# A two-layer graph attention and expert network: the first attention's residual addition on VectorE, two placing operations later

## The chip, the cores and the metric

The kernel runs on one core of a Trainium2 chip. The metric is the device time of one execution in microseconds (us). The engines are named TensorE (PE), VectorE (DVE), ScalarE (ACT), GpSimd (POOL) and SyncE (SP), with the short names as the profile prints them.

## The reference, cut to what matters

x is 128 graphs of 128 nodes with 128 features, in float32; adj is a 128x128 mask shared by all graphs.

```python
def _L0_gnn_ref(x, adj, W, a):          # first attention, one head
    h = jnp.matmul(x, W)
    e = leaky_relu(s1[:, :, None] + s2[:, None, :])      # s1, s2: h times the two halves of a
    attention = softmax(where(adj > 0, e, NEG_BIG))
    return jax.nn.elu(jnp.matmul(attention, h))

x = x + _L0_gnn_ref(_layernorm(x), adj, ...)   # first attention
x = x + _L0_ffn_ref(_layernorm(x), ...)        # 8 experts, 2 per row, ReLU; weights of the two sum to 1
x = x + _L1_gnn_ref(_layernorm(x), adj, ...)   # second attention, 4 heads
x = x + _L1_ffn_ref(_layernorm(x), ...)        # 8 experts, 2 per row, GELU
```

## The kernel before

Each of the two layers (`l` = 0 and 1) has an attention stage and an expert stage. All of x stands in SBUF in the tile `X`, 128 partitions by 128 graphs by 133 elements: 128 features, then mean, variance, two expert weights and the row's number.

**Attention stage.** The work goes by groups of four graphs (`QG`), 32 groups (`NQ`). Every engine runs the same loop over steps t, and does in step t its part for several groups at once, each part with its own lag: a software pipeline. The order on each engine is written out by hand in a function `step`; semaphores join the engines. In step t of the first attention, ScalarE scales the rows of group t; TensorE transposes and projects group t-1 and computes its scores. VectorE takes the scores' row maxima (`maxima`, L960), makes the leaky ReLU (`leaky`, L978), scales the mixed result of group t-4 (`weigh`, L992, tile `hp`) and computes, once ScalarE has made `ex` = exp(hp - 1), `mn` = max(min(ex, 1), hp) (`elu`, L1024). Because `hsb`, the projection, is copied with 1 added and the softmax weights sum to 1, `hp` is h' + 1 and `mn` is elu(h') + 1. GpSimd then adds `mn` to the rows of X (`add_elu`, L429; 128x512 elements), and raises `resid_done`. The surplus 1 is taken back by -2.0 on the second-linear bias `b2_all` of layer 0 (L1258; the second attention adds the other 1).

`resid_done` is waited for by VectorE's second `row_stats` (`row_stats(t, 1)`, group t-5, L929: four `bn_stats`), by TensorE's `transposes2` (L618, group t-5) and by VectorE's `elu` two groups later, which overwrites `mn`.

**Choosing experts.** It goes by batches of two groups, so by pairs of steps. VectorE's `first(t, 0..7)` and `second(t, 0..6)` (L1046 to L1088) find the two best experts of each row in small operations; `second(t, 1)` is L1077. They run in odd steps (the last two of `second` in the even step after). From `pc`, the one-hot choice, TensorE's `ranks` (L643, L645) counts rows per expert pair in PSUM. In the even step VectorE's `place(t, 0..4)` (L1124 to L1139) turns the counts into slots: `place(t, 0)`, L1124, reads PSUM; `place(t, 1)`, L1128, updates `base`; `place(t, 4)` writes `idx_rows` and raises `slots_done`. `weights(t, 3)` is L1111. GpSimd then issues 8 indirect DMAs (L461), one for each graph of the batch, four in each of two steps, which scatter the rows to DRAM by expert pair.

**Expert stage.** It loads 155 tiles of 128 rows in order of expert pair. It starts once all 128 scatters have landed.

GpSimd's queue in step t of the first attention is: `add_elu` of group t-4, then four scatters. VectorE's is the `step` in the diff below.

Of the kernel before, what the change touches and what calls it, by code (L numbers as in the profile page):

```python
# [34 lines left out]
P = 128  # L35
# [17 lines left out]
def build_program(nc, x, adj, gnn_w, gnn_a, gate_w, gate_b, w1, b1, w2, b2, consts, out):  # L53
# [20 lines left out]
    with ExitStack() as ctx:  # L74
# [159 lines left out]
        def there(t, lag, n):  # L234

            return not isinstance(t, int) or 0 <= t - lag < n
# [5 lines left out]
        def wait(eng, s, value):  # L242

            if not isinstance(value, int) or value > 0:
                eng.wait_ge(s, value)
# [126 lines left out]
        def _(pool):  # L372
# [49 lines left out]
                pool.tensor_tensor(xn[q % 2][:, :, :], rows[:, :, 0:P], each(rows[:, :, P + 1], P),  # L422
                                   ALU.mult).then_inc(xn_ready, 1)

            def add_elu(l, q):

                rows = X[:, QG * q:QG * q + QG, 0:P]
                pool.wait_ge(elu_done, l * NQ + q + 1)
                pool.tensor_tensor(rows, rows, mn[q % 2][:, :].rearrange("p (g d) -> p g d", g=QG),  # L429
                                   ALU.add).then_inc(resid_done, 1)  # L430

# [13 lines left out]

            for l in range(2):
                for t in range(-1, NQ + 8 + 2 * l):
                    q = t - 4 - 2 * l
                    if 0 <= q < NQ:
                        add_elu(l, q)  # L450
                    if l and 0 <= t - 2 < NQ:
                        split_sums(t - 2)
                    if l and 0 <= t < NQ:
                        scale_rows(t)
                    if l and of_step(l, t):
                        deviations(l, t)
                    b, part = divmod(t - 8 - 2 * l, BQ)
                    if 0 <= b < NR:
                        pool.wait_ge(slots_done, l * NR + b + 1)
                        for n in range(RG * b + QG * part, RG * b + QG * part + QG):  # L460
                            pool.indirect_dma_start(rows_dram,  # L461
                                                    bass.IndirectOffsetOnAxis(ap=idx_rows[l][:, n:n + 1], axis=0),
                                                    X[:, n, :], None).then_inc(scattered, 16)

                pool.wait_ge(table_done, l + 1)
                if l == 0:

                    for pick, c in ((pick_i, 0), (pick_j, HEADS[1])):
                        pool.memset(pick[:, :, :, :], 0.0).then_inc(consts_pool, 1)
                        for k in range(3):  # L470
                            pool.wait_ge(consts_pool, 5 + 4 * (c > 0) + k)
                            pool.affine_select(out=pick[:, :, :, :], in_=pick[:, :, :, :], compare_op=ALU.not_equal,
                                               fill=1.0, base=-(2 * HEADS[1] * k + c), channel_multiplier=1,
                                               pattern=[[-(P // QG), QG], [-1, HEADS[1]], [0, P]]
                                               ).then_inc(consts_pool, 1)
                result = (out if l else between).rearrange("g p d -> (g p) d")

                def store_rows(t, j, b):


                    if there(t, 0, NT):
                        pool_held(yo_done, NT * l + t + 1)
                        pool.indirect_dma_start(result, bass.IndirectOffsetOnAxis(  # L483
                            ap=xs[j][:, ROW - 1:ROW].bitcast(U32), axis=0), yo[j % 4][:, :], None,
                            bounds_check=NG * P - 1, oob_is_err=False).then_inc(y_out[j % 4], 16)

                tile_steps(pool, store_rows, 0)
# [398 lines left out]
        def _(dve):  # L886
# [29 lines left out]
            for l in range(2):  # L916
# [100 lines left out]
                def elu(t, j):  # L1017

                    if not there(t, 4, NQ):
                        return  # L1020
                    k = j % 2
                    dve.wait_ge(ex_done, l * NQ + t - 3)
                    wait(dve, resid_done, l * NQ + t - 5)
                    dve.scalar_tensor_tensor(mn[k][:, :], ex[k][:, :], 1.0, hp[k][:, :], ALU.min,  # L1024
                                             ALU.max).then_inc(elu_done, 1)

                def take_logits(t):
                    if not there(t, 6 + 2 * l, NQ):
# [113 lines left out]
                def step(t, j, B):  # L1142
                    if l == 0:
# [3 lines left out]
                        weigh(t, j)  # L1147
                        first(t, 0)
                        negated_leaky_max(t, j, 0)
                        place(t, 0)  # L1150
                        row_stats(t, 1)
                        first(t, 1)
                        place(t, 1)
                        row_stats(t, 0)
                        first(t, 2)
                        weights(t, 0)
                        row_moments(t)
                        first(t, 3)
# [11 lines left out]
                        weights(t, 2)  # L1170
                        second(t, 0)
                        second(t, 1)
                        weights(t, 3)
                        for n in range(2, 5):
                            second(t, n)
# [79 lines left out]
                V.tensor_tensor(tvals[:, :, 0], tvals[:, :, 0], tstart[:, :], ALU.add).then_inc(tvals_done, 1)  # L1255
                if l == 0:
                    V.wait_ge(b2_in, 16)
                    V.tensor_scalar(b2_all[:, :, :], b2_all[:, :, :], -2.0, None, ALU.add).then_inc(b2_less, 1)  # L1258
                V.wait_ge(tableT_done, l + 1)
                V.tensor_copy(row_table[:, :], bank[0][0:1, 0:TB]).then_inc(rows_tabled, 1)  # L1260
                V.tensor_copy(pair_table[:, :, 0], bank[1][0:1, 0:TB])
# [88 lines left out]
```

## Time and profile before

| | |
|---|---|
| median of 3 runs | 1410.43 us (1409.03 to 1411.78) |
| profiled execution | 1417.33 us, span 1415.5 us |
| TensorE busy | 1238.0 us, 87% |
| VectorE busy | 1221.2 us, 86% |
| ScalarE busy | 975.5 us, 69% |
| GpSimd busy | 824.4 us, 58% |

The span is the profiled execution from its first to its last instruction. The first attention lies between about 30 and 320 us, the first expert stage up to about 680, the second attention up to about 1105, and the second expert stage behind it. A row of the timeline gives the start in us, the time of the instruction (or of `xN` consecutive ones of a line) in us, the engine, the line, the operation, the tiles it writes and reads and their shapes, and in brackets the idle time of the engine before it and what ended that. Instructions of VectorE are pipelined: the next may start some tens of ns before the one before ends. A row of busy time by stretch gives start and end, the length, then for PE, PEld (weight load), DVE, ACT and POOL the busy us with the number of instructions, then TensorE's granted clock (1.00 is full speed), the share of the DMA engines and GB/s.

### The profile page before, as it was taken

The page shows a single profiled execution, that of the slowest core. Times are in us where ns is not written, and L with a number is a line of the kernel's source. Part 1 is how long each engine was busy: PE and PEld are TensorE (multiplying, and loading weights), DVE is VectorE, ACT ScalarE, POOL GpSimd, SP SyncE. Part 2 cuts the span into 40 slices and gives each one's busy share as a digit, 9 for nine tenths or more (in the row PEclk, how much of TensorE's full clock was granted, in tenths as well). Part 3 has the DMA queues.
Part 4 walks back from the last instruction along what each step waited for, and adds up shares of the span by engine and source line. Part 5 has one row for each costly group of instructions (what it writes and reads, how often), then busy time and mean ns, then how long its engine had stood idle before and what let it go on. Part 6 is the DMA issues. An engine that isn't in the chain of part 4 may idle for free. (4 is left out here: it accounts for less than half of the span.)

```text
span 1415.5 us, 37499 instructions
## 1 busy us (share of the span) xinstructions
PE 1238.0 (87%) x10370; PEld 1146.5 (81%) x10418; DVE 1221.2 (86%) x4839; ACT 975.5 (69%) x3172; POOL 824.4 (58%) x864
## 2 busy tenths in 40 slices
PE   4888888825999999986999999999983699999997
PEld 3777777725999999985888788887882699999997
DVE  2799999957999999975899889999975599999997
ACT  3887778603666666655988888888960366666665
POOL 0156666676555555554548767877766355555554
PEclk9999999856999999997999899999975799999999
DMA  6911111111222222219200000000001122222221
GB/s 186 189 33 32 33 36 34 38 45 37 73 68 67 73 67 72 65 37 252 63 1 25 25 17 25 25 23 23 23 26 37 50 65 66 73 68 70 72 71 34
DMA packets 114407, 82.03 MB, mean 58 GB/s; under 512 B 23239, under 2 KB 105691, under 8 KB 114208
## 3 DMA queue, kind: packets, MB, share of 16 engines
q1 hardware_dynamic: 96096, 45.38, 13.2%
q0 software_dynamic: 18112, 34.27, 7.3%
q8 instruction: 92, 1.51, 0.5%
q14 instruction: 107, 0.88, 0.2%
HBM read 43.44 MB, written 39.66 MB: 59 GB/s over the span
## 5 line engine op out<-in xcount | busy, mean ns | idle before, releaser
L879 ACT ACTIVATE hh<-bank,wst 128x128 f32<-128x128 f32 x1240 | 353.7, 368 | 185.6 <-PE bank L706 185.6
L706 PE MATMUL bank<-xsT,wst 128*128 128x128 f32 x2480 | 331.6, 278 | 0.0
L718 PE MATMUL bank<-experts,hh 128*128 x2480 | 329.5, 276 | 1.1 <-ACT hh L879 1.1
L461 POOL DMA_INDIRECT rows_by_pair<-X,idx_rows x256 | 251.1, 981 | 98.3 <-issue 70.6
L706 PEld LDWEIGHTS bank<-xsT,wst 128*128 128x128 f32 x2480 | 305.4, 194 | 0.0
L718 PEld LDWEIGHTS bank<-experts,hh 128*128 128x128 f32 x2480 | 303.7, 193 | 1.4 <-issue 1.4
L483 POOL DMA_INDIRECT out_dram<-yo,xs x155 | 160.8, 1037 | 146.2 <-issue 80.7
L483 POOL DMA_INDIRECT between_blocks<-yo,xs x155 | 162.2, 1046 | 137.4 <-DVE yo L1301 73.3
L780 ACT ACTIVATE ps<-es,negm 128x128 f32<-128x128 f32 x512 | 164.0, 407 | 0.0
L1281 DVE COPY wst<-experts 128x258 f32 x620 | 155.5, 293 | 0.6
L1278 DVE TENSOR_SCALAR xsn<-xs 128x128 f32<-128x128 f32 x310 | 111.2, 359 | 49.6 <-DMA xs<-rows_by_pair 31.2
L429 POOL TENSOR_TENSOR X<-X,mn 128x512 f32<-128x512 f32 x64 | 76.1, 1189 | 114.8 <-DVE mn L1024 114.2
L605 PE MATMUL bank<-hs,pT 128*128 128x33 f32 x1024 | 135.5, 278 | 0.0
L873 ACT ACTIVATE xsT<-bank 128x128 f32<-128x128 f32 x310 | 90.8, 293 | 62.4 <-PE bank L700 62.3
L960 DVE TENSOR_REDUCE nmx<-bank 128x4 f32<-128x512 f32 x160 | 108.3, 677 | 26.7 <-PE bank L562 17.9
L605 PEld LDWEIGHTS bank<-hs,pT 128*128 128x128 f32 x1024 | 129.8, 199 | 0.6 <-issue 0.6
L1293 DVE SCALAR_TENSOR_TENSOR ya<-bank,xs,xb 128x128 f32<-128x128 f32 x310 | 107.6, 347 | 20.7 <-PE bank L718 6.2
L767 ACT ACTIVATE rel<-bank 128x512 f32<-128x512 f32 x160 | 96.6, 604 | 41.0 <-DVE nmx L960 40.7
L700 PE MATMUL bank<-ident,xsn 128*128 128x128 f32 x310 | 86.2, 278 | 42.9 <-DVE xsn L1278 42.7
L929 DVE BATCH_NORM_STATS2 st<-X 128x6 f32<-128x128 f32 x512 | 110.1, 276 | 14.7 <-POOL X L429 8.8
L978 DVE SCALAR_TENSOR_TENSOR es<-bank,rel 128x512 f32<-128x512 f32 x160 | 109.3, 683 | 15.1 <-ACT rel L767 14.8
L582 PE MATMUL bank<-ident,ps 128*128 128x128 f32 x640 | 104.0, 287 | 12.5 <-ACT ps L777 9.3
(150 smaller groups left out, 2410.1 us busy)
## 6 DMA issues: line engine op xcount, KB each, us to landing
xs<-rows_by_pair SPq DMA_DIRECT2D x310, 66.5 KB
X<-in_x_dram SPq DMA_DIRECT2D x32, 256.0 KB, 4.0
X<-between_blocks SPq DMA_DIRECT2D x32, 256.0 KB, 4.0
experts<-in_L_ffn_W_dram SPq DMA_DIRECT2D x32, 128.0 KB, 2.6
rows_by_pair<-X,idx_rows POOLq DMA_INDIRECT x256, 2.3
between_blocks<-yo,xs POOLq DMA_INDIRECT x155
out_dram<-yo,xs POOLq DMA_INDIRECT x155
rows_by_pair<-no_row SPq DMA_DIRECT2D x1, 1862.0 KB, 15.3
```

The costliest lines, as they stand in the source:

```text
L461: pool.indirect_dma_start(rows_dram, bass.IndirectOffsetOnAxis(ap=idx_rows[l][:, n:n + 1], axis=0), X[:, n, :], None).then_inc(scattered, 16)
L483: pool.indirect_dma_start(result, bass.IndirectOffsetOnAxis(ap=xs[j][:, ROW - 1:ROW].bitcast(U32), axis=0), yo[j % 4][:, :], None, bounds_ ...
L605: mm = pe.matmul(O_[u // 2][:, c:c + hs + 1], p_i, hs1[ph][:, u * H + i, :], start=True, stop=True)
L706: mm = pe.matmul(HH_[k][:, c * P:(c + 1) * P], wst[k][:, c // 2, (c % 2) * P:(c % 2 + 1) * P], xsT[k % 2][:, :], start=True, stop=True)
L718: mm = pe.matmul(y, hh[k % 2][:, 2 * e + c, :], w2_c.rearrange("p a d -> p (a d)"), start=(c == 0), stop=(c == 1))
L780: ins = act.activation(p_i, e_i, ACT.Exp, bias=negm[u][:, i:i + 1])
L879: ins = act.activation(hh[k % 2][:, c, :], HH_[k][:, c * P:(c + 1) * P], func, bias=wst[k][:, c // 2, HID + c % 2:HID + c % 2 + 1])
L929: ins = dve.bn_stats(st[t % RQ][:, i, g, :], graph(q, g, 0, P))
L960: dve.tensor_reduce(nmx[k][:, :], E_[k][:, :].rearrange("p (b c) -> p b c", b=4), AX_X, ALU.max, negate=True).then_inc(max_done, 1)
L978: dve.scalar_tensor_tensor(es[k][:, :], E_[k][:, :], ALPHA, rel[k][:, :], ALU.mult, ALU.add).then_inc(e_done, 1)
L1278: dve.tensor_scalar(xsn[j % 4][:, :], xs[j][:, 0:P], xs[j][:, P:P + 1], xs[j][:, P + 1:P + 2], ALU.subtract, ALU.mult).then_inc(xsn_done, 1)
L1281: copied = dve.tensor_copy(wst[j % 4][:, e, :], experts[:, bass.ds(pair[e], 1), 0:SECOND].rearrange("p a c -> p (a c)"))
```

## The change

In the first attention the addition to X goes from GpSimd to VectorE: a new function `residual` runs one `scalar_tensor_tensor`, X = (mn + (-1)) + X, after `elu` in the same step, behind `second(t, 1)`. GpSimd keeps `add_elu` in the second attention alone. `elu` loses its wait on `resid_done` in the first attention. With the surplus 1 gone, `b2_all` gets -1.0 in place of -2.0. `place(t, 0)` goes behind `row_stats(t, 1)`, and `place(t, 1)` behind `row_stats(t, 0)`. The second attention keeps its order.

```diff
--- before.py
+++ after.py
@@ -422,10 +422,10 @@
                 pool.tensor_tensor(xn[q % 2][:, :, :], rows[:, :, 0:P], each(rows[:, :, P + 1], P),
                                    ALU.mult).then_inc(xn_ready, 1)
 
-            def add_elu(l, q):
+            def add_elu(q):
 
                 rows = X[:, QG * q:QG * q + QG, 0:P]
-                pool.wait_ge(elu_done, l * NQ + q + 1)
+                pool.wait_ge(elu_done, NQ + q + 1)
                 pool.tensor_tensor(rows, rows, mn[q % 2][:, :].rearrange("p (g d) -> p g d", g=QG),
                                    ALU.add).then_inc(resid_done, 1)
 
@@ -445,9 +445,8 @@
 
             for l in range(2):
                 for t in range(-1, NQ + 8 + 2 * l):
-                    q = t - 4 - 2 * l
-                    if 0 <= q < NQ:
-                        add_elu(l, q)
+                    if l and 0 <= t - 6 < NQ:
+                        add_elu(t - 6)
                     if l and 0 <= t - 2 < NQ:
                         split_sums(t - 2)
                     if l and 0 <= t < NQ:
@@ -1020,9 +1019,18 @@
                         return
                     k = j % 2
                     dve.wait_ge(ex_done, l * NQ + t - 3)
-                    wait(dve, resid_done, l * NQ + t - 5)
+                    if l:
+                        wait(dve, resid_done, NQ + t - 5)
                     dve.scalar_tensor_tensor(mn[k][:, :], ex[k][:, :], 1.0, hp[k][:, :], ALU.min,
                                              ALU.max).then_inc(elu_done, 1)
+
+                def residual(t, j):
+
+                    if not there(t, 4, NQ):
+                        return
+                    dve.wait_ge(elu_done, t - 3)
+                    dve.scalar_tensor_tensor(xcols(t - 4, 0, P), mn[j % 2][:, :].rearrange("p (g d) -> p g d", g=QG),
+                                             -1.0, xcols(t - 4, 0, P), ALU.add, ALU.add).then_inc(resid_done, 1)
 
                 def take_logits(t):
                     if not there(t, 6 + 2 * l, NQ):
@@ -1147,12 +1155,12 @@
                         weigh(t, j)
                         first(t, 0)
                         negated_leaky_max(t, j, 0)
-                        place(t, 0)
                         row_stats(t, 1)
                         first(t, 1)
-                        place(t, 1)
+                        place(t, 0)
                         row_stats(t, 0)
                         first(t, 2)
+                        place(t, 1)
                         weights(t, 0)
                         row_moments(t)
                         first(t, 3)
@@ -1170,6 +1178,7 @@
                         weights(t, 2)
                         second(t, 0)
                         second(t, 1)
+                        residual(t, j)
                         weights(t, 3)
                         for n in range(2, 5):
                             second(t, n)
@@ -1255,7 +1264,7 @@
                 V.tensor_tensor(tvals[:, :, 0], tvals[:, :, 0], tstart[:, :], ALU.add).then_inc(tvals_done, 1)
                 if l == 0:
                     V.wait_ge(b2_in, 16)
-                    V.tensor_scalar(b2_all[:, :, :], b2_all[:, :, :], -2.0, None, ALU.add).then_inc(b2_less, 1)
+                    V.tensor_scalar(b2_all[:, :, :], b2_all[:, :, :], -1.0, None, ALU.add).then_inc(b2_less, 1)
                 V.wait_ge(tableT_done, l + 1)
                 V.tensor_copy(row_table[:, :], bank[0][0:1, 0:TB]).then_inc(rows_tabled, 1)
                 V.tensor_copy(pair_table[:, :, 0], bank[1][0:1, 0:TB])
```

## Rows read from the trace of the kernel before

**Rows 1.** Busy time by stretch: start and end, length, each engine, clock, DMA.
```profile
120.00:160.00 40.00, 35.00 (x250) 30.39 (x249) 37.65 (x170) 30.98 (x101) 22.95 (x23) 0.91 0.10 32
```
**Rows 2.** Timeline, VectorE around the ranks: start, us, engine, line, operation, count, idle before.
```profile
151.61 0.39 DVE L1124 TENSOR_TENSOR slm<-bank,base 128x224 f32<-128x224 f32 x1 [0.73 <-PE bank L645]
...
151.92 0.86 DVE L929 BATCH_NORM_STATS2 st<-X 128x6 f32<-128x128 f32 x4
...
201.18 0.39 DVE L1124 TENSOR_TENSOR slm<-bank,base 128x224 f32<-128x224 f32 x1 [0.23 <-PE bank L645]
```
**Rows 3.** Timeline, ScalarE and TensorE in the first attention.
```profile
144.36 0.60 ACT L755 ACTIVATE hsb<-bank 128x512 f32<-128x512 f32 x1 [0.21 <-PE bank L535]
...
146.28 0.40 ACT L777 ACTIVATE ps<-es,negm 128x128 f32<-128x128 f32 x1 [0.32 <-DVE es L978]
...
150.37 0.37 PE L643 MATMUL bank<-pc,lower 128*128 128x252 bf16 x1 [0.50 <-DVE lg L1033]
...
154.48 0.60 ACT L755 ACTIVATE hsb<-bank 128x512 f32<-128x512 f32 x1 [2.73 <-PE bank L535]
...
155.75 0.40 ACT L777 ACTIVATE ps<-es,negm 128x128 f32<-128x128 f32 x1
```
**Rows 4.** Timeline, GpSimd's addition and VectorE beside it.
```profile
139.62 1.18 POOL L429 TENSOR_TENSOR X<-X,mn 128x512 f32<-128x512 f32 x1 [2.94 <-DVE mn L1024]
...
139.65 1.18 DVE L1111 TENSOR_TENSOR X<-num,den 128x16 f32<-128x16 f32 x1
...
147.32 1.18 POOL L429 TENSOR_TENSOR X<-X,mn 128x512 f32<-128x512 f32 x1 [1.14 <-DVE mn L1024]
...
147.40 1.18 DVE L1077 TENSOR_TENSOR eq<-eq,cst 128x64 f32<-128x64 f32 x1
```
**Rows 5.** Timeline, L1077 and L1111 with no addition running.
```profile
300.08 0.22 DVE L1077 TENSOR_TENSOR eq<-eq,cst 128x64 f32<-128x64 f32 x1
...
304.30 0.18 DVE L1111 TENSOR_TENSOR X<-num,den 128x16 f32<-128x16 f32 x1
```
**Rows 6.** Timeline, L1024 at the first loaded pair, two in a row, the last ones.
```profile
64.14 0.68 DVE L1024 SCALAR_TENSOR_TENSOR mn<-ex,hp 128x512 f32<-128x512 f32 x1
...
129.77 0.68 DVE L1024 SCALAR_TENSOR_TENSOR mn<-ex,hp 128x512 f32<-128x512 f32 x1
...
146.55 0.68 DVE L1024 SCALAR_TENSOR_TENSOR mn<-ex,hp 128x512 f32<-128x512 f32 x1
...
261.33 0.68 DVE L1024 SCALAR_TENSOR_TENSOR mn<-ex,hp 128x512 f32<-128x512 f32 x1
...
275.62 0.68 DVE L1024 SCALAR_TENSOR_TENSOR mn<-ex,hp 128x512 f32<-128x512 f32 x1
```
**Rows 7.** Timeline, the instruction after L1024 at 146.55.
```profile
147.15 0.22 DVE L1075 TENSOR_TENSOR eq<-l,lm 128x64 f32<-128x64 f32 x1
```
**Rows 8.** Timeline, the mix of the first attention at either clock.
```profile
151.41 2.05 PE L602 MATMUL bank<-hsb,pT 128*128 128x128 f32 x8
...
200.99 1.14 PE L602 MATMUL bank<-hsb,pT 128*128 128x128 f32 x8
```
**Rows 9.** Busy time by stretch of 1.2 us, columns as in rows 1.
```profile
117.20:118.40 1.20, 1.20 (x10) 1.19 (x9) 0.47 (x4) 1.20 (x3) 0.90 (x2) 0.50 0.22 70
```
**Rows 10.** Timeline, GpSimd at the end of the first attention.
```profile
285.06 0.98 POOL L461 DMA_INDIRECT rows_by_pair<-X,idx_rows  x1 [0.59 <-DVE idx_rows L1139]
...
289.93 1.18 POOL L429 TENSOR_TENSOR X<-X,mn 128x512 f32<-128x512 f32 x1
...
296.55 0.97 POOL L461 DMA_INDIRECT rows_by_pair<-X,idx_rows  x1 [0.30 <-DVE idx_rows L1139]
```
**Rows 11.** Timeline, VectorE in the first steps.
```profile
51.67 0.69 DVE L960 TENSOR_REDUCE nmx<-bank 128x4 f32<-128x512 f32 x1 [1.83 <-PE bank L562]
```
**Rows 12.** Timeline, a scatter of GpSimd and a VectorE operation during it.
```profile
145.22 0.96 POOL L461 DMA_INDIRECT rows_by_pair<-X,idx_rows  x1 [0.30 <-issue]
...
145.42 0.23 DVE L1059 TENSOR_TENSOR oh<-eq,c 128x64 f32<-128x64 f32 x1
```

## The prediction

> **What bounds the kernel now.** The table of busy time by stretch comes first. In the middle of the first attention (120 to 160 us) VectorE is busy 37.65 of 40 us, and TensorE, ScalarE and GpSimd less [rows 1]. That is a share; whether VectorE sets the pace has to be seen in order of time. The instructions of one pair of steps show two things. VectorE goes from one operation to the next with a single printed wait per pair, 0.73 us, or 0.23 us where TensorE's clock stayed up [rows 2]. TensorE and ScalarE wait for VectorE once each per pair: ScalarE 0.32 us for `es`, TensorE 0.50 us for `lg` [rows 3]. So VectorE leads, and the two others are close behind it.
>
> Part of VectorE's busy time is not work. The `tensor_tensor` on 64 elements (L1077) and the one on 16 elements (L1111) take 1.18 us each whenever GpSimd's residual addition (L429, 1.18 us) starts just before them: 139.62 and 139.65, 147.32 and 147.40 [rows 4]. Without such a neighbour the same two lines take 0.22 and 0.18 us [rows 5]. The work repeats in pairs of steps (a batch is two groups of four graphs), with L1077 in the odd step and L1111 in the even one. `elu` at L1024 starts 12 loaded pairs between 64.14 and 261.33 us, which gives (261.33 - 64.14) / 12 = 16.43 us for a pair; the last pair, without loads of x, takes 275.62 - 261.33 = 14.29 us [rows 6].
>
> **What goes.** GpSimd's 32 additions of the first attention go, and with them the two blocked operations of a pair: 1.18 - 0.22 = 0.96 us at L1077 and 1.18 - 0.18 = 1.00 us at L1111, together 1.96 us a pair on the engine that leads [rows 4, 5]. GpSimd's own time is worth nothing in the middle, as it has 8 scatters per pair to issue and idles otherwise. In the tail it is worth something, see below.
>
> **What comes.** VectorE gets one `scalar_tensor_tensor` of 128x512 f32 per step, all operands in SBUF. Its nearest row is L1024, the same operation and size: 0.68 us, and the next instruction starts 147.15 - 146.55 = 0.60 us after it [rows 6, 7]. The operand X has rows 133 elements apart, which no row of this operation shows; GpSimd's addition reads the same rows but is another engine. I take 0.60 us in the even step. In the odd step it follows `second(t, 1)`, and `second(t, 2)` has to wait for that one anyway. The dependent ones stand 147.40 - 147.15 = 0.25 us apart [rows 4, 7], and about 0.12 to 0.14 us of this is waiting that the new operation fills (estimate), so I take 0.46 us. Sum 1.06 us a pair; the bounds are 0.92 (both filled so) and 1.36 (both at the whole 0.68). Its wait for `elu_done` costs nothing, as one or two small operations stand between. Behind the waiting instruction are `weights(t, 3)` or `second(t, 2)`; their readers (the scatters, the ranks) are counted in what follows. Where no batch is due, in the first steps, some 0.1 us is exposed, in time in which VectorE idles anyway.
>
> **What moves.** `place(t, 0)` reads what TensorE's ranks leave in PSUM, and VectorE waits 0.73 us for them in a pair whose ranks run at the low clock, 0.23 us otherwise [rows 2]. Now the four `bn_stats` of `row_stats(t, 1)` come first; they take 0.86 us [rows 2], about 0.77 to the next start, so the wait goes, or 0.05 us stays. These statistics no longer wait for GpSimd: VectorE itself wrote the rows a step ago. `place(t, 1)` comes after `row_stats(t, 0)`. Nothing between these and `row_moments` was added, so ScalarE gets the moments no later. TensorE's `logits` waits for `place(t, 1)`, but comes behind mix (2.05 us at the low clock, [rows 8]), project, transposes and scores, so it gains nothing and loses nothing. No DMA is issued by the moved instructions; x loads of SP don't wait for them. The removed wait of `elu` on the residual of two steps before cost nothing, and the -1.0 in place of -2.0 on b2 is the same instruction.
>
> **VectorE's pair afterwards.** From a low-clock pair, 16.78 us (129.77 to 146.55, [rows 6]): 16.78 - 0.73 - 1.96 + 1.06 = 15.15 us. A pair that waited 0.23 us is 0.50 us shorter and gives the same, 15.15.
>
> **What is late next.** TensorE and ScalarE have a loop of their own: ScalarE's `hsb` copy, exponentials, scaled rows, TensorE's transposes, ranks, mix, projection, and `hsb` again. Its slack in the pair shown is what it waited for VectorE. From `hsb` (144.36) to the first exponential (146.28) it took 1.92 us in the odd step, and 155.75 - 154.48 = 1.27 us in the even one, where it waited for nothing: 0.65 us. The ranks waited 0.50 us more for `lg` [rows 3]. So this loop alone needs 16.78 - 0.65 - 0.50 = 15.63 us at the low clock, which is longer than VectorE's 15.15. At the full clock the mix alone is 2.05 - 1.14 = 0.91 us shorter [rows 8], so the loop is at most 14.7 us, and VectorE leads. The granted clock is 0.50 in a stretch of a few us in most pairs (here around 117 us, half of full speed, 1.2 GHz) [rows 9]; its place drifts against the pair. TensorE idles less after the change, since the 0.50 us wait before the ranks and part of the one for exponentials go, which should make the drops no more frequent. I take 15.4 us, about the middle of 15.15 and 15.63.
>
> **The sum**, against the profiled execution's own 1417.33 us:
> - 12 loaded pairs x (16.43 - 15.4) = 12.4 us.
> - The last full pair: 14.29 us with the same stalls in it, 1.96 - 1.06 + 0.2 = 1.1, taken as 1.0.
> - From 275.62 to the slots of the next batch (284.6): one L1077, one L1111 and one wait of 0.75 us: 1.96 + 0.7 - 1.06 = 1.6, taken as 1.5.
> - The tail is a queue of GpSimd's scatters. The batch that starts at 285.06 has an addition in its middle (289.93, 1.18 us), and the next batch starts at 296.55, 0.30 us after the last scatter [rows 10]. Without the addition 8 scatters of 0.97 + 0.30 = 1.27 us take 10.2 where the batch took 11.49: 1.3 us. VectorE's slots for the next batch come just in time there; it loses a stall and a wait of its own in this stretch, so it isn't late.
> - The first steps: VectorE idles 1.83 us for scores [rows 11], so the new operation hides, and no L1077 or L1111 is there to be freed: 0. If that cover were gone, it would cost 0.6 us each in three steps.
>
> Sum 16.2 us, all of which moves the rest of the kernel forward, as the expert stage starts once the last scatter has landed. The profiled execution would take 1401.1 us. It stands 6.9 us above the median of the runs, 1410.43, which I carry over unchanged: 1410.4 - 16.2 = 1394.2 us.
>
> **A rule against the trace.** During a scatter (145.22, 0.96 us) VectorE's `tensor_tensor` with two SBUF operands (145.42) takes its usual 0.23 us [rows 12]. The Trainium skill, GPSIMD Engine Reference, Specifications, says that GpSimd's SBUF interfaces are shared with VectorE and contend with VectorE instructions that have two SBUF inputs. Taken broadly, this would make the new operation stall beside scatters; SBUF — State Buffer, "SBUF: two separate sides", narrows it to a GpSimd operation that reads SBUF, with an exclusive lock for the whole instruction. The row on the scatter fits the narrow form, for small operations.
>
> **Rivals.**
> - *VectorE alone leads, at 15.15 us a pair*: 12 x 1.28 + 3.8 = 19.2 us, 1391.2 us. For it: the loop at full clock has 0.45 us or more of room. Against it: most pairs have a drop. Chance 0.22.
> - *The loop of TensorE and ScalarE leads in every pair, at 15.63 us*: 12 x 0.80 + 3.8 = 13.4 us, 1397.0 us. Chance 0.18. With one more wait somewhere in it, such as the ranks behind a late `lg`, up to 1402: chance 0.06.
> - *Nothing to speak of* (within 0.2%, 2.8 us): a loop that I don't see holds the pair at 16.2 us or more. Against it are the waits on VectorE on both sides. Chance 0.05. That the stalls stay, because the scatters cause them and not the addition, belongs here; against it is that L1077 and L1111 end with the addition each time.
> - *Slower*: the scatters lock out the two large operations. Before, `elu` at L1024 hardly ever ran beside a scatter, as the addition that waited for it held the queue; afterwards the 8 scatters run for 10.2 us on end, over the next `elu` and its residual. If each then waits out a scatter (0.97 us), a pair takes 15.15 + 1.94 = 17.1 us, and with 12 pairs 0.66 us longer the time is 1410.4 + 7.9 = 1418 us; the edges give back nothing, as they pay the same. It turns slower from 0.64 us per large operation on. Only rows of small operations speak against it. Chance 0.04.
>
> **How the numbers follow.** The middle case has 0.45. The range reaches from the VectorE case with an operation at 0.92 a pair (12 x 0.14 = 1.7 us less, 1389.5) to the late loop, cut at 1401. It leaves out 0.05, 0.04 and most of 0.06, and some of the spread of the runs, which is 1.4 us to each side. About 0.2%, 2.8 us, is what a measurement of this kernel can tell from no change. Faster 0.91, same 0.05, slower 0.04.
>
> **What would show it.** After the change L1077 should take 0.22 us and L1111 0.18 us in every step; the new line 0.68 us, x32, with no idle before it; the wait at L1124 near 0 in the middle; pairs of 15.15 to 15.6 us, with VectorE idling a little for scores or `lg` in pairs that have a clock drop; and the last scatter some 16 us earlier. The forecast is wrong if the new operation is longer than 0.68 us, if the scatters stretch it, or if TensorE's clock is down for longer.

## The result and the profile after

The changed kernel takes 1387.33 us (median of 4, 1386.83 to 1388.38) against 1409.79 us before: a ratio of 0.9838, 95% interval 0.9813 to 0.9863. That is 22.5 us less where 16.2 were forecast, and 2.2 us under the low end of the forecast range.

The stage that was changed can be followed in the two traces. It ends with the first load of sorted rows. The queue of SyncE, before and after (start in us, length, engine, line, issues):

```profile
321.79 4.37 SPq L365 DMA_DIRECT2D xs<-rows_by_pair  x8
```
```profile
300.44 42.89 SPq L365 DMA_DIRECT2D xs<-rows_by_pair  x19
```

So the first attention gave 321.79 - 300.44 = 21.35 us of the 22.5. (The two profiled executions, 1417.33 and 1386.83 us, are further apart than the medians; the second attention, whose code is the same, took 469.1 us in one and 458.7 in the other, at a mean granted clock of 0.89 and 0.92.) Piece by piece, with L1024 as the mark (it has the same line number in both kernels; before in [rows 6, 10]):

| piece | before | after | less | forecast |
|---|---|---|---|---|
| up to the first loaded pair | 64.14 | 63.88 | 0.26 | 0 |
| 12 loaded pairs | 197.19 | 179.89 | 17.30 | 12.4 |
| last full pair | 14.29 | 13.53 | 0.76 | 1.0 |
| on to the next batch's scatters | 9.44 | 7.85 | 1.59 | 1.5 |
| that batch's 8 scatters | 11.49 | 10.18 | 1.31 | 1.3 |
| rest to the first load | 25.24 | 25.11 | 0.13 | 0 |

A loaded pair takes 14.99 us on average where it took 16.43: nine take 14.94 or 14.95, two with a clock drop 15.66 and 15.68, and the last of the twelve 14.04. This is VectorE in one pair after the change; the rows answer to [rows 2, 4, 6, 7]:

```profile
138.62 0.68 DVE L1024 SCALAR_TENSOR_TENSOR mn<-ex,hp 128x512 f32<-128x512 f32 x1
139.22 0.22 DVE L1083 TENSOR_TENSOR eq<-l,lm 128x64 f32<-128x64 f32 x1
139.47 0.22 DVE L1085 TENSOR_TENSOR eq<-eq,cst 128x64 f32<-128x64 f32 x1
139.61 0.68 DVE L1032 SCALAR_TENSOR_TENSOR X<-mn,X 128x512 f32<-128x512 f32 x1
140.21 0.21 DVE L1087 TENSOR_REDUCE c<-eq 128x8 f32<-128x64 f32 x1
...
142.33 0.15 DVE L968 SCALAR_TENSOR_TENSOR negm<-nmx 128x4 f32<-128x4 f32 x1
142.40 0.86 DVE L928 BATCH_NORM_STATS2 st<-X 128x6 f32<-128x128 f32 x4
143.18 0.37 DVE L1132 TENSOR_TENSOR slm<-bank,base 128x224 f32<-128x224 f32 x1
143.47 0.87 DVE L928 BATCH_NORM_STATS2 st<-X 128x6 f32<-128x128 f32 x4
...
144.96 0.36 DVE L1140 TENSOR_TENSOR slm<-slm,pc 128x224 f32<-128x224 f32 x1
...
146.95 0.17 DVE L1116 TENSOR_TENSOR num<-is_first,EX 128x16 f32<-128x16 f32 x1
147.07 0.69 DVE L1032 SCALAR_TENSOR_TENSOR X<-mn,X 128x512 f32<-128x512 f32 x1
147.68 0.17 DVE L1119 TENSOR_TENSOR X<-num,den 128x16 f32<-128x16 f32 x1
```

L1085 is the old L1077 and takes 0.22 us; L1119 is the old L1111 and takes 0.17; the new operation (L1032) takes 0.68; the placing operation (L1132) has no wait in brackets any more.

The second thing that changed is TensorE's clock. Busy time by stretch over the 12 loaded pairs, columns as in [rows 1], the kernel before and then the changed one:

```profile
64.14:261.33 197.19, 172.98 (x1237) 150.87 (x1236) 187.16 (x833) 154.85 (x492) 117.25 (x116) 0.92 0.11 36
```
```profile
63.88:243.77 179.89, 163.12 (x1237) 141.56 (x1236) 175.09 (x857) 153.98 (x493) 91.72 (x92) 0.98 0.13 40
```

The same 1237 matmuls run at a mean granted clock of 0.98 instead of 0.92. Counted in steps of 1 us, 9 stretches at half speed are left as 2.

### The profile page after: what moved, and what is told of

Its sections match the earlier page's. It is cut to its first block and busy times, and to the rows that moved or that the text cites. A ratio compares the mean times of both kernels' runs of the same rounds, so it can differ in the third digit from the quotient of the medians.

```text
span 1385.0 us, 37469 instructions
## 1 busy us (share of the span) xinstructions
PE 1216.0 (88%) x10370; PEld 1126.1 (81%) x10418; DVE 1208.5 (87%) x4871; ACT 973.7 (70%) x3172; POOL 789.2 (57%) x832
## 5 line engine op out<-in xcount | busy, mean ns | idle before, releaser
L959 DVE TENSOR_REDUCE nmx<-bank 128x4 f32<-128x512 f32 x160 | 108.2, 676 | 23.9 <-PE bank L561 16.3
L604 PEld LDWEIGHTS bank<-hs,pT 128*128 128x128 f32 x1024 | 127.0, 195 | 0.6 <-issue 0.6
L977 DVE SCALAR_TENSOR_TENSOR es<-bank,rel 128x512 f32<-128x512 f32 x160 | 109.2, 682 | 16.5 <-ACT rel L766 16.2
L1306 DVE SCALAR_TENSOR_TENSOR xb<-b_all,xs,xb_lo 128x128 f32<-128x128 f32 x310 | 107.7, 347 | 1.7 <-DVE xb_lo L1293 0.3
```

Source lines behind the costliest of these rows:

```text
L604: mm = pe.matmul(O_[u // 2][:, c:c + hs + 1], p_i, hs1[ph][:, u * H + i, :], start=True, stop=True)
L959: dve.tensor_reduce(nmx[k][:, :], E_[k][:, :].rearrange("p (b c) -> p b c", b=4), AX_X, ALU.max, negate=True).then_inc(max_done, 1)
L977: dve.scalar_tensor_tensor(es[k][:, :], E_[k][:, :], ALPHA, rel[k][:, :], ALU.mult, ALU.add).then_inc(e_done, 1)
```

## The experiments

The times are medians; the ratios are to the kernel before on the same chip. Pair, drops and the stage's end are each read from one profiled execution. "Drops" are stretches at half speed in the 12 loaded pairs, read from busy time in steps of 1 us.

| run | us | ratio, interval | pair, us | drops | stage ends |
|---|---|---|---|---|---|
| changed kernel, again | 1389.7 | 0.9855 (0.9829 to 0.9881) | 15.05 | 3 | 301.2 |
| residual only | 1398.1 | 0.9910 (0.9882 to 0.9938) | 15.73 | 8 | 313.7 |
| residual only, again | 1396.7 | single | 15.69 | 7 | 311.1 |
| placing only | 1402.5 | 0.9958 (0.9932 to 0.9983) | 15.85 | 4 | 314.6 |
| before, again | 1408.0 | single | 16.45 | 9 | 322.6 |
| residual twice | 1405.9 | 0.9963 (0.9937 to 0.9989) | 16.21 | 4 | 319.7 |
| short residual | 1376.6 | 0.9759 (0.9721 to 0.9797) | 14.04 | 0 | 287.9 |
| idle addition | 1421.4 | 1.0081 (1.0058 to 1.0104) | 17.14 | 6 | 332.0 |
| idle memset | 1390.2 | 0.9861 (0.9800 to 0.9922) | 15.15 | 4 | 304.5 |
| delay in even steps | 1395.0 | 0.9895 (0.9843 to 0.9948) | 15.43 | 6 | 308.3 |
| delay in odd steps | 1395.0 | 0.9895 (0.9844 to 0.9947) | 15.51 | 5 | 307.7 |
| late mn | 1386.4 | 0.9833 (0.9777 to 0.9889) | 14.12 | 0 | 293.8 |
| late mn, again | 1378.4 | 0.9787 (0.9759 to 0.9814) | 14.11 | 0 | 292.4 |
| both attentions | 1379.3 | 0.9775 (0.9750 to 0.9801) | 15.05 | 3 | 301.8 |
| late mn, second attention on VectorE | 1373.1 | 0.9741 (0.9719 to 0.9763) | 14.11 | 0 | 292.7 |

### The changed kernel again

> The changed kernel once more, beside the others on one chip. 1387 us; the first attention ends (the first load of sorted rows) near 300.4 us, pairs of 14.94 us with 1 to 4 of them longer by 0.7 us, and the stages behind it vary by up to 10 us with TensorE's clock, not with this change.

Measured: 1389.7 us, the stage ends at 301.2 us, three pairs of 15.67 us and the others at 14.95. It is the neighbour on the same chip for the runs below called late mn, again, and both attentions.

### The two parts apart

The residual without the moved placing operations, as a diff against the changed kernel:

```diff
+                        place(t, 0)
                         row_stats(t, 1)
                         first(t, 1)
-                        place(t, 0)
+                        place(t, 1)
                         row_stats(t, 0)
                         first(t, 2)
-                        place(t, 1)
```

> The change without the moved placing operations. Theory (VectorE leads; the wait for the ranks is on its path): a pair of steps takes 14.94 + 0.38 = 15.3 us while TensorE's clock stays up and 15.8 us where it drops, so 12 pairs cost 4.6 to 10 us more than with the whole change: 1392 to 1397 us. Rival (the move is worth nothing, the ranks are ready by then anyway once the stalls are gone): 1387 us, no wait at the first placing operation.

Measured: 1398.1 us, 10.8 more than the changed kernel and 1 us above the range expected. VectorE waits for the ranks again, longest here:

```profile
163.81 0.39 DVE L1132 TENSOR_TENSOR slm<-bank,base 128x224 f32<-128x224 f32 x1 [1.15 <-PE bank L644]
```

Pairs are 15.32 to 15.40 us with the clock up, and 15.7 to 16.3 with a drop, longer than the 15.8 expected, where the wait is up to 1.15 us. The rival without a wait falls.

The moved placing operations without the residual, against the kernel before (the same lines the other way round):

> The kernel before with the two placing operations moved and nothing else. Theory: L1077 and L1111 keep their 1.18 us, the wait for the ranks goes, a pair takes 16.78 - 0.88 = 15.9 us, 12 pairs save 6.4 us: 1403 us. Rival (all of the gain is from the stalls): 1410 us.

Measured: 1402.5 us, and pairs of 15.90 to 15.96 us:

```profile
160.95 1.18 DVE L1077 TENSOR_TENSOR eq<-eq,cst 128x64 f32<-128x64 f32 x1
165.14 0.37 DVE L1124 TENSOR_TENSOR slm<-bank,base 128x224 f32<-128x224 f32 x1
```

The stall stands, the wait is gone. The move alone ends the stage at 314.6 and so saves 7.2 us of it, the residual alone 8.1 (313.7) to 10.7 us (311.1), both 21.35. The parts give more together than one by one, by 3.5 to 6 us.

### Who leads, and what the new operation costs

Twice the new operation, the first time into a spare tile:

```diff
+                    dve.scalar_tensor_tensor(spare[:, :, :], mn[j % 2][:, :].rearrange("p (g d) -> p g d", g=QG),
+                                             -1.0, xcols(t - 4, 0, P), ALU.add, ALU.add)
                     dve.scalar_tensor_tensor(xcols(t - 4, 0, P), mn[j % 2][:, :].rearrange("p (g d) -> p g d", g=QG),
```

> The changed kernel with the new VectorE operation done twice (the first time into a spare tile). Theory (VectorE leads everywhere): 0.60 us more a step, a pair takes 14.94 + 1.20 = 16.1 us, 32 steps less the first three cost 17 us: 1404 us. On the clock: if TensorE's clock drops because it idles behind VectorE, the drops come back (10 stretches in the first attention of the kernel before, 3 in the changed one); if they came with GpSimd's addition, 3 stay 3. Rival (TensorE and ScalarE lead): under 8 us more.

Measured: 1405.9 us, pairs of 16.14 to 16.20 us where no drop is long: 1.2 us for two operations, VectorE leads. The drops come back only in part, 4 of them (one is twice as long as the others, 6.4 us), though this pair is nearly as long as the old one.

The same with `xcols(t - 4, 0, 8)` in place of `xcols(t - 4, 0, P)` (and the first 8 columns of mn). This kernel leaves out the addition for the other 120 of the 128 columns, so its output is not the reference's, and it serves for its time alone:

> The changed kernel with the new VectorE operation over 8 of the 128 columns only, so most of the residual is left out in the first attention; its place and its waits stay. Theory (VectorE leads at 14.94 us): a pair gets up to 2 x 0.5 us shorter and stops at the loop of TensorE and ScalarE, 14.2 to 14.3 us at the full clock: 12 x 0.7 = 8 us less, first attention ends near 292 us. Rival (the loop leads already, as my prediction half assumed): under 2 us.

Measured: 1376.6 us, pairs of 14.10 to 14.13 us, no drop, and the stage ends at 287.9 us where 292 was expected. Together with the double one this brackets the operation: 14.12, 14.94, 16.15 us. The loop of TensorE and ScalarE is no longer than 14.12 us at the full clock, and the trace shows that it sets this pace. TensorE's and ScalarE's listed waits are on each other, none on VectorE. VectorE has no wait in brackets, but the distances from one start to the next do show some. The ranks and the placing operation that reads them:

```profile
137.10 0.86 DVE L928 BATCH_NORM_STATS2 st<-X 128x6 f32<-128x128 f32 x4
137.33 0.60 PE L644 MATMUL bank<-pc,onesb 128*128 128x224 bf16 x8
137.97 0.39 DVE L1132 TENSOR_TENSOR slm<-bank,base 128x224 f32<-128x224 f32 x1
```

The placing operation starts 0.87 us after the statistics ahead of it, in place of 0.78 in the changed kernel (142.40 to 143.18), and right behind the last of the ranks (137.93). Another 0.04 us stands between L959 and L1041, which reads TensorE's logits (0.62 in place of 0.58), and 0.02 behind the placing operation. The short operation itself saves 0.48 + 0.50 us of a pair, which would give 14.94 - 0.98 = 13.96 us; with these 0.15 us of waiting it is 14.11, the 14.12 measured.

### What makes the long operations long

GpSimd adds two spare tiles into a third, at the old place of its addition:

```diff
+                    if l == 0 and 0 <= t - 4 < NQ:
+                        pool.wait_ge(elu_done, t - 3)
+                        wait(pool, spared, t - 4)
+                        pool.tensor_tensor(spare[2][:, :], spare[0][:, :], spare[1][:, :], ALU.add).then_inc(spared, 1)
```

> The changed kernel, and GpSimd does an addition of the same size at its old place in the first attention (two spare tiles into a third), for which nobody waits; the output stays the reference's. Theory (a clash of the two engines over SBUF, not a wait for the result): L1085 and L1119 (the old L1077 and L1111) or the new operation beside them take up to 1.2 us again, 1.0 to 2.0 us more a pair, 15.9 to 16.9 us, 1400 to 1415 us. Rival (the long operations waited for something of the residual itself): 1387 us, both lines at 0.2 us.

Measured: 1421.4 us, slower than the kernel before and 6 us above the range expected. VectorE, then GpSimd, in one pair:

```profile
142.72 0.69 DVE L1039 SCALAR_TENSOR_TENSOR X<-mn,X 128x512 f32<-128x512 f32 x1
143.34 1.24 DVE L1126 TENSOR_TENSOR X<-num,den 128x16 f32<-128x16 f32 x1
...
151.15 1.27 DVE L1092 TENSOR_TENSOR eq<-eq,cst 128x64 f32<-128x64 f32 x1
152.34 0.68 DVE L1039 SCALAR_TENSOR_TENSOR X<-mn,X 128x512 f32<-128x512 f32 x1
```
```profile
142.78 1.77 POOL L456 TENSOR_TENSOR spare<-spare 128x512 f32<-128x512 f32 x1 [2.14 <-DVE mn L1031]
...
151.07 1.27 POOL L456 TENSOR_TENSOR spare<-spare 128x512 f32<-128x512 f32 x1 [1.12 <-DVE mn L1031]
```

Nobody waits for this addition and it shares no data with anyone; L1092 (the old L1077) takes 1.27 us and L1126 (the old L1111) 1.24 us all the same, and end with it. So it is a clash of the engines over SBUF. It works both ways: where VectorE's large operation starts first (142.72), GpSimd's takes 1.77 us in place of 1.18. The pair is 17.06 to 17.08 us where no drop is long, and the two stalls account for it: 14.94 + 1.05 + 1.07 = 17.06.

The same with a memset of 128x1024, in place of the addition:

```diff
-                        pool.tensor_tensor(spare[2][:, :], spare[0][:, :], spare[1][:, :], ALU.add).then_inc(spared, 1)
+                        pool.memset(spare[:, :], 0.0).then_inc(spared, 1)
```

> The changed kernel, and GpSimd does a memset of 128x1024 f32 into a spare tile at the place of its old addition; nobody waits for it. Theory (the clash is over reads of SBUF): no VectorE operation gets longer, pairs of 14.94 us, 1387 us. Rival (any GpSimd operation on SBUF blocks VectorE's operations with two SBUF inputs): as with the idle addition, 1400 us or more.

Measured: 1390.2 us. GpSimd, then VectorE:

```profile
139.14 0.95 POOL L454 MEMSET spare<- 128x1024 f32 x1 [1.16 <-DVE mn L1029]
```
```profile
139.25 0.23 DVE L1090 TENSOR_TENSOR eq<-eq,cst 128x64 f32<-128x64 f32 x1
139.39 0.68 DVE L1037 SCALAR_TENSOR_TENSOR X<-mn,X 128x512 f32<-128x512 f32 x1
```

This operation of GpSimd, which only writes, blocks nobody; it takes 0.95 to 0.97 us in all 32 steps. Pairs are 14.95 to 15.00 us, apart from three with a drop. The pair of runs agrees with the Trainium skill, SBUF — State Buffer, "SBUF: two separate sides": between a VectorE operation with two SBUF inputs and a GpSimd operation that reads SBUF the first takes the ports for its whole duration.

### Which step the clock minds

One more VectorE operation of 0.42 us ahead of the leaky ReLU, in even steps or in odd ones:

```diff
+                        if t % 2 == 0 and 8 <= t < NQ:
+                            dve.scalar_tensor_tensor(spare[:, :], hp[j % 2][:, 0:2 * P], 1.0, hp[j % 2][:, 0:2 * P], ALU.mult,
+                                                     ALU.add)
                         leaky(t, j, 0)
```

> The changed kernel with one more VectorE operation (128x256 f32, about 0.4 us, into a spare tile) ahead of the leaky ReLU in even steps, those that place. Pairs of 14.94 + 0.33 = 15.3 us, 4 us more: 1391 us. On TensorE's clock: theory P (the drops come of a wait of TensorE for the exponentials in the even step, just ahead of its 0.6 us wait for the scaled rows) has 7 to 10 stretches at the low clock in the 12 loaded pairs; theory S (they go with TensorE's idle time in sum) has 3 to 5, the same as with the delay in odd steps.

> The same extra VectorE operation, but in odd steps. VectorE's pairs are 15.3 us as well, 1391 us. Theory P (it matters in which step TensorE waits): 2 to 3 stretches at the low clock, as in the changed kernel. Theory S (the sum of idle time matters): as many as with the delay in even steps.

Measured: 1395.0 us both, pairs of 15.28 us with the clock up in both, 6 and 5 drops. 4 us more than expected, as the drops came back. By one profile each the step in which VectorE is late makes no difference, so theory P, which had 7 to 10 and 2 to 3 drops, falls. Theory S hardly stands either: placing only has a pair of 15.9 us and 4 drops, residual only 15.3 us and 8.

Second profiles of the two kernels with the old order of the placing operations:

> The kernel before once more, for a second profile. If the number of stretches at TensorE's low clock goes with the order of the placing operations and the stalls, there are 8 to 10 in the 12 loaded pairs again (9 in the first profile) and pairs of 16.3 and 16.8 us; if the 9 were chance, anything from 2 on.

> The change without the moved placing operations, once more, for a second profile. If the old order of the placing operations brings the drops, 7 to 9 in the 12 loaded pairs (8 in the first profile; 2 and 3 in the two profiles of the whole change); if chance, 2 to 4 may come.

Measured: 9 and 7 drops, as in the first profiles (9 and 8). With the new order the nine kernels that keep `elu` in its place have 0 to 6. In the four kernels that have two profiles the numbers come again, so they belong to the kernel. The old order goes with more drops, but the new one alone doesn't keep the clock up: the six of the idle addition last 6.4 to 6.8 us each, where nearly all others last 3.0 to 3.4, and the mean granted clock over its 12 pairs is 0.90, below the 0.92 of the kernel before. What step of TensorE's work brings a drop, and how the order acts on it, is open.

### Moving mn instead of the addition

The stall needs a VectorE operation with two SBUF inputs beside the addition. So the addition can stay on GpSimd if `elu` comes last in VectorE's step, ahead of a reciprocal, the maxima and the scaling, which have one SBUF input at most. Against placing only:

```diff
                         first(t, 7)
-                        elu(t, j)
                         weights(t, 2)
...
                         place(t, 4)
+                        elu(t, j)
```

> The addition stays on GpSimd, the placing operations are moved as in the change, and in the first attention the operation that makes mn goes to the end of VectorE's step, so that GpSimd's 1.2 us fall on operations of VectorE that read PSUM or have one input (reciprocal, maxima, scaling). Theory (the stall is a clash between GpSimd's addition and VectorE operations with two SBUF inputs): L1077 0.22 us and L1111 0.18 us with no new operation on VectorE; VectorE's pair is 14.94 - 1.01 = 13.9 us, and the loop of TensorE and ScalarE leads with about 14.3 us (14.94 less 0.25 and 0.39 us that ScalarE still waits in a pair); 12 x 0.64 - 1.3 us in GpSimd's queue at the end: 1381 us. Rival (any VectorE operation stalls, or the late addition makes the statistics wait): the 1.2 us are found again at L960, L992 or L929, and the time is 1387 us or more.

> The addition on GpSimd and mn at the end of VectorE's step, once more and with more rounds, to compare with the changed kernel on the same chip. In the first look its first attention ended 6.7 us earlier (293.8 against 300.4), but the second attention took 6.7 us longer, at a lower clock of TensorE. Theory (that was chance): 1380 to 1383 us, 4 to 7 us under the changed kernel. Rival (the later stages start at another phase of the clock every time and give it back): the same as the changed kernel within 2 us.

VectorE and then GpSimd in the first of the two runs:

```profile
157.77 0.69 DVE L1024 SCALAR_TENSOR_TENSOR mn<-ex,hp 128x512 f32<-128x512 f32 x1
158.38 0.17 DVE L985 RECIPROCAL rinv<-rowsum 128x4 f32<-128x4 f32 x1
158.47 0.66 DVE L960 TENSOR_REDUCE nmx<-bank 128x4 f32<-128x512 f32 x1
159.04 0.18 DVE L1033 TENSOR_TENSOR lg<-bank,X 128x32 f32<-128x32 f32 x1
159.14 0.68 DVE L992 TENSOR_TENSOR hp<-bank,rinv 128x512 f32<-128x512 f32 x1
```
```profile
158.55 1.18 POOL L429 TENSOR_TENSOR X<-X,mn 128x512 f32<-128x512 f32 x1 [0.28 <-DVE mn L1024]
```

None of the four that follow L1024 is stretched. The pair is 14.17 us, 0.24 more than the 13.93 that the work alone would give: 0.11 of it between L1063 and L1075, which depend on each other and which L1024 no longer separates, the rest in hundredths. The stage ends at 293.8 and 292.4 us against 300.4 and 301.2. In total the first run only equals the changed kernel, 1386.4 us; the second, on one chip with the changed kernel, is 11.2 us faster, 1378.4 against 1389.7. Most of the difference lies in the second attention, whose code is the same: 465.4 and 458.8 us. The profiled execution of the kernel before was late there too (first row), its second profile not. The stretch goes from the second attention's first load of x to the first load of the second expert stage:

```profile
637.30:1106.40 469.10, 399.33 (x3430) 344.61 (x3478) 395.81 (x1525) 356.85 (x945) 319.95 (x359) 0.89 0.15 44
```
```profile
638.90:1097.80 458.90, 388.40 (x3430) 334.65 (x3478) 395.86 (x1525) 355.63 (x945) 320.32 (x359) 0.92 0.15 44
```

With a granted clock of 0.89 in place of 0.92 it takes 10 us more. That is why the profiled execution before, 1417.33 us, stood above the median, and why the stage's end tells more here than a total.

### The same exchange in the second attention

The changed kernel, with `residual` after `second(t, 3)` in the second attention too, no `add_elu`, and b2 left as it is:

> The changed kernel, and the second attention's addition goes to VectorE too (minus 1 there as well, so b2 keeps its values). In the second attention GpSimd's addition falls beside operations that read PSUM, so no stall is there to be freed, and VectorE is busy 93% there. Theory (the exchange pays by the stall it frees): 32 x 0.6 = 19 us of new work where VectorE leads most of the time, 10 to 19 us slower than the changed kernel: 1397 to 1406 us. Rival (taking the addition off GpSimd is what helps, by whatever way): 1380 us or less.

Measured: 1379.3 us, faster by 10.4 us than the changed kernel beside it, and by 8.0 us than its first runs. The theory fell, and with it its premise. Groups of lines of VectorE from 700 to 1030 us, the changed kernel first and then this one (line, shapes, count, busy, mean ns, idle):

```profile
L968 DVE SCALAR_TENSOR_TENSOR negm<-nmx 128x4 f32<-128x4 f32 x103 | 21.7, 211 | 0.0
...
L1069 DVE SCALAR_TENSOR_TENSOR l<-oh,lm 128x64 f32<-128x64 f32 x14 | 12.8, 912 | 0.0
```
```profile
L1030 DVE SCALAR_TENSOR_TENSOR X<-mn,X 128x512 f32<-128x512 f32 x27 | 18.6, 688 | 0.5
...
L966 DVE SCALAR_TENSOR_TENSOR negm<-nmx 128x4 f32<-128x4 f32 x104 | 14.3, 138 | 0.0
...
L1067 DVE SCALAR_TENSOR_TENSOR l<-oh,lm 128x64 f32<-128x64 f32 x14 | 3.0, 212 | 0.0
```

There was a stall to be freed, at L1069, 912 ns where it needs 212, and in part of the small L968: 14 x 0.70 + 104 x 0.073 = 17.4 us, about what the 27 new operations cost (27 x 0.6 = 16.2). I had looked at L1077 alone, which isn't hit there. The second attention in three profiles, the changed kernel's first and second and then this one:

```profile
617.15:1075.85 458.70, 388.77 (x3430) 335.06 (x3478) 395.05 (x1525) 355.50 (x945) 320.30 (x359) 0.92 0.15 44
617.59:1080.14 462.55, 396.41 (x3430) 341.86 (x3478) 394.75 (x1525) 355.70 (x945) 320.12 (x359) 0.90 0.15 44
618.13:1069.43 451.30, 384.83 (x3430) 334.68 (x3478) 395.38 (x1557) 356.53 (x945) 282.35 (x327) 0.92 0.15 45
```

It takes 451.3 us. Of the 11.3 us against the changed kernel beside it some 4 go with that one's lower clock, 0.90; at the same 0.92 the gain is 7.4 us, and no run with the addition on GpSimd there took less than 457.3. VectorE is busy as long as before (395 us in all three), so the gain isn't VectorE's saved work but less waiting: from 700 to 1030 us it idles 2.7 us for TensorE ahead of its reciprocal, where it was 5.8 in the kernel beside it, part of this by the clock. Whether GpSimd's freed queue brings that was not tried.

Late mn in the first attention and VectorE's residual in the second, with -1.0 on b2:

> In the first attention the addition stays on GpSimd with mn at the end of VectorE's step (1378 us alone), in the second it goes to VectorE (1379 us on top of the changed kernel). If the two gains add up: the changed kernel near 1388, less 9 and less 9, so 1370 us. If the second attention gave its 8 to 10 us only by chance of the clock: 1378 us.

Measured: 1373.1 us (1370.9 to 1374.0), a ratio of 0.9741 (0.9719 to 0.9763). Of the two gains against the changed kernel, 11.2 and 10.4 us, 15.8 us are there (1409.3 x 0.9855 = 1388.9 for the changed kernel on this chip, less 1373.1), where 18 were expected. The rival of 1378 us falls. The stage's end and the second attention agree with that: 292.7 against 301.2 us, and 453.5 against 458.7. Part of each single gain was a difference in clock, as above. This is the fastest version.

## Why the prediction was right or wrong

- **What bounds the kernel.** Right: VectorE leads, and the two 1.18 us operations were a clash with GpSimd's addition. The idle addition shows the clash by itself, the double residual that VectorE leads.
- **What goes, 1.96 us a pair.** Right, 1.97 by the starts of the instructions around the two lines.
- **What comes, 1.06 us a pair.** 1.01: in the odd step 0.48 (140.21 - 139.47 = 0.74, less 0.26 for dependent neighbours), in the even step 0.53. The bounds of 0.92 and 1.36 held, and rows 133 elements apart cost nothing.
- **What moves, the wait of 0.73 us.** Undersized. From `negm` to the third placing operation VectorE took 154.24 - 150.73 = 3.51 us before and 144.96 - 142.33 = 2.63 after, with the same instructions between:

```profile
150.73 0.15 DVE L969 SCALAR_TENSOR_TENSOR negm<-nmx 128x4 f32<-128x4 f32 x1
...
154.24 0.36 DVE L1132 TENSOR_TENSOR slm<-slm,pc 128x224 f32<-128x224 f32 x1
```

  That is 0.88 us. The idle time in brackets runs from the end of one instruction to the start of the next, while unhindered neighbours overlap by 0.08 us; the wait is worth that more, 0.81 us. The other 0.07 us lie in hundredths between the instructions that follow. So VectorE's pair became 16.78 - 0.88 - 1.97 + 1.01 = 14.94 us, not 15.15. 12 x 0.21 = 2.5 us of the miss, of which the wait is 1.8.
- **What is late next: the step that failed.** "I take 15.4 us, about the middle of 15.15 and 15.63." Measured are 14.99 us on average, 14.94 or 14.95 in nine pairs of twelve. The step took for granted that the clock keeps dropping in most pairs. The loop's length at the low clock was right, 15.63 us: the pairs with a drop after the change last 15.66 to 15.68 us, VectorE waiting 0.42 us for scores there:

```profile
193.44 0.69 DVE L959 TENSOR_REDUCE nmx<-bank 128x4 f32<-128x512 f32 x1 [0.42 <-PE bank L561]
```

  But there are 2 or 3 such pairs of 12. 12 x (15.4 - 15.15) = 3.0 us were priced, and 2 x 0.73 = 1.5 were due, so this step missed 1.5 us. The remaining 0.9 of the 4.9 us missed in the loaded pairs is the last of the twelve, 14.04 us, 0.9 shorter than the others. At the full clock the loop had been bounded by 14.7 us; the short residual shows 14.12. The text had said that TensorE would idle less and the drops be "no more frequent", and then priced them as if they stayed.
- **The edges.** 1.59 against 1.5, 1.31 against 1.3, 0.76 against 1.0, and 0.26 where nothing was counted: right; with the 0.13 of the rest, 4.05 us in sum against 3.8.
- **The rivals.** The one that came out is the first, VectorE alone, which had a chance of 0.22 and 1391.2 us; it was 3.9 us too high, 2.5 by VectorE's shorter pair, and 1.4 within the spread of the runs. The scatters didn't lengthen the new operation, so the slower rival is out.
- **The range.** Its low end took the cheapest new operation into account, but gave the wait and the stalls no spread; with 14.94 us for VectorE alone, 12 x 1.49 + 3.8 = 21.7 us less was to be had, 1388.7 us, and the measured time is another 1.4 us lower, which is within the spread of the runs.

## What to carry to other kernels

A VectorE operation of a few elements that lasts as long as a large one, here 1.18 us in place of 0.22, is not working but stalled, and the profile books it as busy, not idle; compare each line's duration with its shortest one, in every stage, before calling an engine full. If it ends with a GpSimd operation that reads SBUF, there are two cures: give VectorE the work, or put VectorE operations with at most one SBUF input beside it, which adds no operation to either engine and was the better one in the first attention here. When the leading engine gets faster, price the followers at the clock that they will then have, and write both cases down as rivals rather than taking their middle.

## What the runs showed of the hardware that was not expected

- A scatter of GpSimd (an indirect DMA, 0.96 us) takes 1.36 us where it starts during VectorE's new operation; VectorE's isn't lengthened. Where the scatter starts first, as at 138.50 with L1024 at 138.62, both keep their time. The leaky ReLU (L977), as large but with one of its two inputs in PSUM, doesn't lengthen a scatter. From 60 to 300 us eight scatters start during L1032 and take 1.35 to 1.37 us, and four during L977 and take 0.96. This fits two inputs in SBUF as the cause; no run was made to show it. GpSimd in the changed kernel, and that pair:

```profile
138.50 0.96 POOL L460 DMA_INDIRECT rows_by_pair<-X,idx_rows  x1 [0.30 <-issue]
139.76 1.36 POOL L460 DMA_INDIRECT rows_by_pair<-X,idx_rows  x1 [0.30 <-issue]
...
198.13 0.68 DVE L977 SCALAR_TENSOR_TENSOR es<-bank,rel 128x512 f32<-128x512 f32 x1
198.27 0.96 POOL L460 DMA_INDIRECT rows_by_pair<-X,idx_rows  x1 [0.30 <-issue]
```

- The number of clock drops came again in each kernel and went with the order of the instructions: 9 and 9, 8 and 7 with the old order of two small VectorE operations, 2 and 3 with the new one. It doesn't follow the pair's length (4 drops at 16.2 us, 8 at 15.7).
- Two executions of one kernel can differ by 10 us in the second attention alone, by TensorE's granted clock there, 0.89 or 0.92.
